# Square passes ahead of the bias pass, logarithms behind both exponentials, in an eight-core attention layer

## The chip, the cores and the metric

One Trainium2 chip, 8 cores, the same program on each. The time is that of the slowest core, in microseconds of the device. Everything is float32.

## The reference

One post-norm layer on x (1 x 2048 x 128), 16 heads of width 64:

```python
q, k, v = heads(x @ qkv_w.T)                 # 16 x 2048 x 64
q, k = rope(q, c, s), rope(k, c, s)
kb = -p * log1p(a * |pos_i - pos_j|)         # p, a per head
attn = softmax(q @ k.T * SCALE + kb)
x = layernorm(x + (attn @ v) @ out_w.T)
x = layernorm(x + x @ sign(ffn_w).T)
```

## The kernel before

Each core has 256 of the 2048 queries (two tiles of 128) and all keys. The attention runs over 16 **units**: unit u is head pair u // 2 with query tile u % 2. A unit has two halves of the keys, so there are 32 **steps** i = 2u and 2u + 1. What happens to a unit:

- `score(i)` (TensorE, line 389): the scores of both heads against 1024 keys, into the one set of four PSUM banks `sc_ps`. It waits until the step before has been biased.
- `bias(i, h)` (vector engine, line 532), here the bias pass: adds head h's distance term from the table `toe`, writes 1024 columns of `prob[u % 2][h]`, and keeps the row minimum. In the odd step `maximum` (line 540) follows. `prob` has two buffers, so the pass waits until the same half of unit u - 2 has been moved out (`moved`, line 530).
- `exponential(u, h)` (ScalarE, line 694), in place over 2048 columns.
- `turn_squares(u, h)` (vector engine, line 554), here the square pass: transposes 32 x 32 squares in place, one head at a time.
- `move(u)` (SyncE's queue, line 265): 16 copies that bring the squares into `pM`, first eight for the first half of the keys (part 0), then eight for the second. It waits for both square passes of the unit and for `times_v(u - 2)`.
- `times_v(u)` (TensorE, line 403): 32 products with v; `copy_output(u)` (ScalarE, line 701) takes the result out of PSUM, `project_out(u)` (TensorE, line 413) multiplies by the output weights, `residual(u, h)` (vector engine, line 573) adds it up.

Beside this the projections of later pairs go on (TensorE lines 353, 356, 360; `empty` on ScalarE, lines 636 to 662), three PSUM banks in turn. Keys and queries of pairs 1 to 7 are rotated by position on GpSimd (lines 335 to 339), with halves swapped by four copies on SyncE's queue, `rotate` (line 231). `rotate(pair)` waits for all of the pair's K and Q blocks to be emptied and for GpSimd's work on the pair before. In the loop SyncE does, for even u, `rotate((u + 6) // 2)` and then `move(u + 2)`, for odd u `move(u + 2)` alone; the last rotation stands in u = 8.

`logarithm(n)` (ScalarE, line 685) makes the table `toe` of head n in one of three buffers. It waits until head n - 3 has been biased for the last time; the bias passes of a pair's first query tile wait for it.

Every engine works through a list in written order. TensorE's in the loop:

```python
for u in range(UNITS):
    times_v(u)
    score(2 * u + 6)
    for job in loop_job[u]:
        project(job)
    project_out(u)
    score(2 * u + 7)
```

The even u has two V and two K blocks in `loop_job[u]`, the odd u also the Q block.

Of the kernel before, what the change touches and what calls it, by code (L numbers as in the profile page):

```python
# [33 lines left out]
UNITS = NPAIR * QT  # L34
# [13 lines left out]
def two_pi_parts():  # L48
# [16 lines left out]
FILL = [  # L65
# [5 lines left out]
]  # L71
# [15 lines left out]
def layer(nc, a):  # L87
    with ExitStack() as ctx:
# [101 lines left out]
        def bank_of(job):  # L190
            return opening_banks[number[job]][:] if job in OPENING else general(job)[:]
# [29 lines left out]
        def keys_of(t, c):  # L221

            return t[:, c // 2, W * (c % 2):W * (c % 2) + W]
# [242 lines left out]
        def _(dve):  # L466
# [40 lines left out]
            for c in range(4):  # L507
                part = (slice(0, P), c // 2, slice(0, W) if c % 2 == 0 else slice(W, HK))
# [7 lines left out]
            def bias(i, h):  # L516
                if i >= STEPS:
                    return
                u, half = i // 2, i % 2
                pair, qt = u // 2, u % 2  # L520
                n = 2 * pair + h
                if qt == 0:
                    if pair:
                        dve.wait_ge(logged, n + 3)
                    else:
                        dve.wait_ge(logged, 2 * half + h + 1)
                dve.wait_ge(scored, i + 1)
                if i >= 4:

                    dve.wait_ge(moved[u % 2][half], 128 * (u // 2))  # L530
                c0 = P * qt + S - HALF * (half + 1)
                vec.tensor_tensor_reduce(prob[u % 2][h][:, HALF * half:HALF * half + HALF],  # L532
                                         sc_ps[:, 2 * h:2 * h + 2].rearrange("p a b -> p (a b)"),
                                         toe[n % TOE_RING][:, c0:c0 + HALF][:, ::-1], 1.0, BIG, ALU.add, ALU.min,
                                         neg_max_h[:, u % 2, h, half:half + 1]).then_inc(biased, 1)

            def maximum(u, h):
                dve.wait_ge(biased, 4 * u + 3 + h)
                n = 2 * (u // 2) + h
                vec.tensor_scalar(neg_max[:, u % 2, h:h + 1], neg_max_h[:, u % 2, h, 0:1],  # L540
                                  neg_max_h[:, u % 2, h, 1:2], p_all[:, n:n + 1], ALU.min, ALU.mult
                                  ).then_inc(max_done, 1)

            def bias_and_maximum(i, h):
                bias(i, h)
                if i % 2 and i < STEPS:
                    maximum(i // 2, h)

            def turn_squares(u, h):

                if u >= UNITS:
                    return
                dve.wait_ge(exp_done, 2 * u + h + 1)
                vec.transpose(prob[u % 2][h], prob[u % 2][h]).then_inc(squares, 1)  # L554

            def invert(u):
                if u >= UNITS:
                    return
                r = u % RING
                dve.wait_ge(exp_done, 2 * u + 2)  # L560
                if u >= RING:
                    dve.wait_ge(y_added, 2 * (u - RING + 1))
                vec.reciprocal(inv_sum[:, r, :], row_sum[:, r, :]).then_inc(inv_done, 1)
# [12 lines left out]

            for h in range(2):
                bias_and_maximum(0, h)
            for u in range(-2, UNITS):
                for part in range(2):  # L580
                    for h in range(2):
                        bias_and_maximum(2 * u + 5 + part, h)
                    turn_squares(u + 2, part)
                invert(u + 2)
                if 0 <= u < UNITS - 1:
                    residual(u, 0)
                    residual(u, 1)
# [30 lines left out]
        def _(act):  # L618
# [7 lines left out]
            def empty(job):  # L626
                n = number[job]
                bank = bank_of(job)
                act.wait_ge(proj_done, n + 1)
                kind = job[0]  # L630
                if kind == "V":
                    pair = job[1]
                    if pair >= V_RING:

                        act.wait_ge(pv_done, 2 * (pair - V_RING) + 2)
                    sca.activation(v_sb[pair % V_RING][:, 4 * job[2]:4 * job[2] + 4].rearrange("p b d -> p (b d)"),  # L636
                                   bank, ACT.Copy).then_inc(proj_out, 1)
                elif kind == "WV":
                    sca.activation(wv[:, BANK * job[1]:BANK * job[1] + BANK], bank, ACT.Copy).then_inc(proj_out, 1)  # L639
                elif kind == "TQ":  # L640
                    sca.activation(rope_t[:, :, :, HALF:HK], bank.rearrange("p (a b w) -> p a b w", a=2, b=2),
                                   ACT.Copy).then_inc(proj_out, 1)
                elif kind in ("TC", "TS"):
                    sca.activation(keys_of(cos_t if kind == "TC" else sin_t, job[1]), bank,
                                   ACT.Copy).then_inc(proj_out, 1)
                else:
                    pair = job[1]
                    to = rot if kind in ("QR", "KR") else raw[pair % K_RING]
                    if kind == "Q" or (kind == "K" and job[2] == 0):
                        if pair >= K_RING:  # L650

                            act.wait_ge(scored, 4 * (pair - K_RING) + 4)
                        if pair == 2:

                            act.wait_ge(proj_done, NO)
                    if kind in ("Q", "QR"):
                        if pair == 0:
                            act.wait_ge(scales, 2)
                        sca.activation(to[:, :, HALF:HK], bank[:, 0:Q].rearrange("p (b w) -> p b w", b=2),
                                       ACT.Copy, scale=q_scale[:, pair:pair + 1]).then_inc(proj_out, 1)  # L660
                    else:
                        sca.activation(keys_of(to, job[2]), bank, ACT.Copy).then_inc(proj_out, 1)  # L662
# [15 lines left out]
            def logarithm(n, c0=0, c1=TOE):  # L678

                if n >= H:  # L680
                    return
                if n >= TOE_RING:

                    act.wait_ge(biased, 8 * ((n - TOE_RING) // 2) + 7 + (n - TOE_RING) % 2)
                sca.activation(toe[n % TOE_RING][:, c0:c1], dist[:, c0:c1], ACT.Ln,  # L685
                               scale=a_all[:, n:n + 1], bias=1.0).then_inc(logged, 1)

            def exponential(u, h):
                if u >= UNITS:
                    return  # L690
                act.wait_ge(max_done, 2 * u + h + 1)
                if u >= RING:
                    act.wait_ge(inv_done, u - RING + 1)
                sca.activation(prob[u % 2][h], prob[u % 2][h], ACT.Exp, bias=neg_max[:, u % 2, h:h + 1],  # L694
                               scale=neg_p[:, 2 * (u // 2) + h:2 * (u // 2) + h + 1], accum_out=row_sum[:, u % RING, h:h + 1]).then_inc(exp_done, 1)

            def copy_output(u):
                act.wait_ge(pv_done, u + 1)
                if u >= 2:
                    act.wait_ge(out_done, 2 * u - 2)  # L700
                sca.activation(o_sb[u % 2][:], o_ps[:, 0:P], ACT.Copy).then_inc(o_copied, 1)  # L701
# [19 lines left out]
                empty(job)  # L721
            exponential(1, 0)
            empty(FILL[3][3])
            logarithm(3)
            exponential(1, 1)
            for job in FILL[3][4:] + FILL[4]:
                empty(job)
            for u in range(UNITS):
                exponential(u + 2, 0)
                copy_output(u)  # L730
                if u % 2:
                    logarithm(u + 4)
                exponential(u + 2, 1)
                for job in loop_job[u]:
                    empty(job)
                if u % 2 == 0:
                    logarithm(u + 4)

            sca.preload_act_table_set("sqrt_and_others")
            for n in range(2):  # L740
# [58 lines left out]
```

## Time and profile before

| | us |
|---|---|
| median of 3 runs | 300.78 (300.32 to 302.17) |
| the profiled execution | 302.69 |
| span of its slowest core, 5 | 300.9 |
| spans of the eight cores | 291.2 to 300.9 |
| TensorE busy on core 5 | 231.5 (77%) |
| vector engine busy | 192.2 (64%) |
| ScalarE busy | 157.3 (52%) |
| GpSimd busy | 116.7 (39%) |

All rows below are of the profiled execution and, where nothing else is said, of core 5. Its times count from the first instruction; about 1.8 us of the execution lie outside the span. A busy share is an average over start, loop and tail.

### The profile page before, as it was taken

The numbers are of one execution on the slowest core, as the hardware profiler recorded it, in microseconds if no ns is written. First come the engines' busy times: TensorE is split into PE (matmuls) and PEld (weight loads), VectorE is DVE, ScalarE is ACT, GpSimd is POOL, SyncE is SP. The second block draws the span as 40 slices with busy tenths as digits, with TensorE's granted clock in tenths as the row PEclk, the third lists the DMA queues.
The fourth block names the chain that finished last, engine by engine and source line by source line (L and its number), as shares of the span: only waits on it lengthen the run. The fifth ranks groups of instructions, "written<-read, shape, count | busy, mean of one in ns | idle before, by whom it ended". The sixth has DMA issues, their size and how long they took to land.

```text
span 300.9 us, 4654 instructions; the slowest of 8 cores (291.2 to 300.9 us)
## 1 busy us (share of the span) xinstructions
PE 231.5 (77%) x1730; PEld 148.6 (49%) x1730; DVE 192.2 (64%) x293; ACT 157.3 (52%) x199; POOL 116.7 (39%) x56
## 2 busy tenths in 40 slices
PE   0889896887791699879985999599749779774572
PEld 0434362264560376437642775286427546364461
DVE  1947667774930888388827893689378988781123
ACT  1079985958381077807780679067806575170021
POOL 0620059508926940693059505950496000000000
PEclk9999997999798599969996999689959999796775
DMA  3995061888358686968895878686977686787700
GB/s 93 240 263 82 11 150 44 209 183 201 80 130 206 149 207 157 215 126 196 181 214 113 190 171 201 150 208 141 220 148 184 154 207 140 166 209 175 168 2 17
DMA packets 27863, 47.43 MB, mean 158 GB/s; under 512 B 5952, under 2 KB 9152, under 8 KB 27072
## 3 DMA queue, kind: packets, MB, share of 16 engines
q1 hardware_dynamic: 26832, 45.39, 66.8%
q10 hardware_dynamic: 1008, 1.74, 2.0%
q8 instruction: 14, 0.23, 0.3%
q14 instruction: 9, 0.07, 0.1%
HBM read 5.16 MB, written 0.13 MB: 18 GB/s over the span
## 4 chain that ended last, share of the span: by engine, by line
PE 32%; SPq 27%; DMA 12%; DVE 11%; issue 6%; ACT 6%; POOL 5%; DVEq 0%; POOLq 0%; ACTq 0%
SPq L265 21%; PE sc_ps L389 10%; PE o_ps L403 9%; DMA pM_t<-prob_t 8%; SPq L231 6%; PE g_ps L356 5%; PE g_ps L360 4%; DVE prob_t L532 3%; DVE prob_t L554 3%; DMA rot_t<-raw_t 2%; POOL raw_t L339 2%; POOL raw_t L335 2%; DMA freq_c_t<-freqs 2%; POOL rot_t L336 2%; ACT raw_t L662 2%
## 5 line engine op out<-in xcount | busy, mean ns | idle before, releaser
L532 DVE CUSTOM_DVE_ANT_0 prob_t<-sc_ps,toe_t 128x1024 f32<-128x1024 f32 x64 | 76.8, 1219 | 55.9 <-DMA pM_t<-prob_t 41.3
L694 ACT ACTIVATE prob_t<-prob_t,neg_max_t,neg_p_t 128x2048 f32<-128x2048 f32 x32 | 66.9, 2092 | 80.1 <-DVE neg_max_t L540 80.1
L389 PE MATMUL sc_ps<-raw_t 64*128 64x512 f32 x256 | 75.4, 713 | 33.4 <-DVE neg_max_h_t L532 33.4
L554 DVE STREAM_TRANSPOSE prob_t<-prob_t 128x2048 f32<-128x2048 f32 x32 | 73.8, 2309 | 15.8 <-ACT prob_t L694 15.8
L403 PEld LDWEIGHTS o_ps<-pM_t,v_t 128*64 128x64 f32 x1024 | 65.3, 154 | 24.2 <-issue 24.2
L335 POOL TENSOR_TENSOR raw_t<-raw_t,rope_t_t 128x1152 f32<-128x1152 f32 x14 | 36.8, 2628 | 103.1 <-DMA rot_t<-raw_t 78.8
L403 PE MATMUL o_ps<-pM_t,v_t 128*64 128x128 f32 x1024 | 69.1, 300 | 8.9 <-DMA pM_t<-prob_t 8.9
L389 PEld LDWEIGHTS sc_ps<-raw_t 64*128 64x128 f32 x256 | 26.6, 215 | 58.2 <-issue 57.5
L360 PEld LDWEIGHTS g_ps<-wv_t,xM_t 128*128 128x128 f32 x256 | 31.3, 191 | 15.6 <-issue 15.6
L339 POOL TENSOR_TENSOR raw_t<-raw_t,rot_t 128x1152 f32<-128x1152 f32 x14 | 36.9, 2639 | 1.1
L336 POOL TENSOR_TENSOR rot_t<-rot_t,rope_t_t 128x1152 f32<-128x1152 f32 x14 | 36.8, 2628 | 0.0
L360 PE MATMUL g_ps<-wv_t,xM_t 128*128 128x128 f32 x256 | 34.2, 281 | 0.0
L685 ACT ACTIVATE toe_t<-dist_t,a_all_t 128x2176 f32<-128x2176 f32 (+2 forms) x18 | 34.0, 1901 | 0.0
L356 PE MATMUL g_ps<-xT_t,wk_t 128*128 128x512 f32 x56 | 28.4, 606 | 2.2 <-ACT wv_t L639 1.5
L636 ACT ACTIVATE v_t<-g_ps 128x512 f32<-128x512 f32 x32 | 18.5, 592 | 7.1 <-PE g_ps L360 7.1
L573 DVE SCALAR_TENSOR_TENSOR y_t<-g_ps,inv_sum_t,y_t 128x128 f32<-128x128 f32 x32 | 10.9, 341 | 16.1 <-PE g_ps L413 15.5
L662 ACT ACTIVATE raw_t<-g_ps 128x512 f32<-128x512 f32 x31 | 18.3, 597 | 5.4 <-PE g_ps L356 5.4
L701 ACT ACTIVATE o_sb_t<-o_ps 128x128 f32<-128x128 f32 x16 | 4.3, 266 | 24.5 <-PE o_ps L403 24.5
L356 PEld LDWEIGHTS g_ps<-xT_t,wk_t 128*128 128x128 f32 x56 | 9.0, 190 | 7.8 <-issue 3.4
L413 PE MATMUL g_ps<-wo_t,o_sb_t 64*128 64x128 f32 x64 | 7.9, 319 | 5.5 <-ACT v_t L636 3.4
L413 PEld LDWEIGHTS g_ps<-wo_t,o_sb_t 64*128 64x128 f32 x64 | 5.0, 184 | 12.0 <-issue 10.5
L540 DVE TENSOR_SCALAR neg_max_t<-neg_max_h_t,p_all_t 128x1 f32<-128x1 f32 x32 | 8.7, 273 | 1.2
(90 smaller groups left out, 108.6 us busy)
## 6 DMA issues: line engine op xcount, KB each, us to landing
pM_t<-prob_t SPq DMA_DIRECT2D x256, 128.0 KB, 2.4
rot_t<-raw_t SPq DMA_DIRECT2D x24, 288.0 KB, 4.3
rot_t<-raw_t SPq DMA_DIRECT2D x8, 144.0 KB, 2.7
xT_t<-xT ACTq DMA_DIRECT2D x4, 256.0 KB, 7.6
dist_t<-distances SPq DMA_DIRECT2D x1, 576.0 KB, 10.7
v_t<-wv SPq DMA_DIRECT2D x2, 256.0 KB, 11.1
dist_t<-distances SPq DMA_DIRECT2D x1, 512.0 KB, 11.7
wo_t<-wo SPq DMA_DIRECT2D x2, 256.0 KB, 12.1
```

What stands on the lines that cost most here:

```text
L265: sp.dma_start(pM[32 * r:32 * r + 32, u % 2, :, i].rearrange("p h n q -> p h (n q)"), prob_all[32 * i:32 * i + 32, u % 2, :, MV * r:MV * r ...
L335: nc.gpsimd.tensor_tensor(r, r, half_of(cos_t, half), ALU.mult).then_inc(pool_step, 1)
L336: nc.gpsimd.tensor_tensor(t, t, half_of(sin_t, half), ALU.mult).then_inc(pool_step, 1)
L339: nc.gpsimd.tensor_tensor(r, r, t, ALU.add).then_inc(k_added, 1)
L356: mm = nc.tensor.matmul(bank, w, xT[:, W * job[2]:W * job[2] + W], start=True, stop=True)
L360: mm = nc.tensor.matmul(bank[:, P * i:P * i + P], xM[:, P * n:P * n + P], wv[:, P * job[1]:P * job[1] + P], start=True, stop=True)
L389: mm = nc.tensor.matmul(sc_ps[:, 2 * h + c], k[rows, qt, HALF:HK], k[rows, half, W * c:W * c + W], start=True, stop=True)
L403: mm = nc.tensor.matmul(o_ps[D * h:D * h + D, 0:P], v_sb[pair % V_RING][:, n, D * h:D * h + D], pM[:, u % 2, h, :, n, :], start=(n == 0), ...
L532: vec.tensor_tensor_reduce(prob[u % 2][h][:, HALF * half:HALF * half + HALF], sc_ps[:, 2 * h:2 * h + 2].rearrange("p a b -> p (a b)"), toe ...
L554: vec.transpose(prob[u % 2][h], prob[u % 2][h]).then_inc(squares, 1)
L685: sca.activation(toe[n % TOE_RING][:, c0:c1], dist[:, c0:c1], ACT.Ln, scale=a_all[:, n:n + 1], bias=1.0).then_inc(logged, 1)
L694: sca.activation(prob[u % 2][h], prob[u % 2][h], ACT.Exp, bias=neg_max[:, u % 2, h:h + 1], scale=neg_p[:, 2 * (u // 2) + h:2 * (u // 2) + ...
```

## The change

Two engines' lists are written in another order; no instruction is added or taken away. On the vector engine, in the loop, both square passes of unit u + 2 come ahead of the bias passes of step 2u + 6 (before: head 0's ahead of them, head 1's behind them). At the start both bias passes of steps 1 and 2 come ahead of unit 0's square passes. On ScalarE the odd u no longer has a logarithm between its two exponentials: one stands behind both, the second behind the emptying of the projections; the even u has none. The first three or four logarithms shift accordingly. SyncE's queue, with the rotation in it, TensorE and GpSimd have the same lists as before.

```diff
@@ -576,11 +576,19 @@
 
             for h in range(2):
                 bias_and_maximum(0, h)
-            for u in range(-2, UNITS):
-                for part in range(2):
-                    for h in range(2):
-                        bias_and_maximum(2 * u + 5 + part, h)
-                    turn_squares(u + 2, part)
+            for i in (1, 2):
+                for h in range(2):
+                    bias_and_maximum(i, h)
+            for h in range(2):
+                turn_squares(0, h)
+            invert(0)
+            for u in range(-1, UNITS):
+                for h in range(2):
+                    bias_and_maximum(2 * u + 5, h)
+                for h in range(2):
+                    turn_squares(u + 2, h)
+                for h in range(2):
+                    bias_and_maximum(2 * u + 6, h)
                 invert(u + 2)
                 if 0 <= u < UNITS - 1:
                     residual(u, 0)
@@ -721,20 +729,23 @@
                 empty(job)
             exponential(1, 0)
             empty(FILL[3][3])
+            exponential(1, 1)
             logarithm(3)
-            exponential(1, 1)
-            for job in FILL[3][4:] + FILL[4]:
+            for job in FILL[3][4:]:
                 empty(job)
+            for job in FILL[4]:
+                empty(job)
+            logarithm(4)
             for u in range(UNITS):
                 exponential(u + 2, 0)
                 copy_output(u)
+                exponential(u + 2, 1)
                 if u % 2:
                     logarithm(u + 4)
-                exponential(u + 2, 1)
                 for job in loop_job[u]:
                     empty(job)
-                if u % 2 == 0:
-                    logarithm(u + 4)
+                if u % 2:
+                    logarithm(u + 5)
 
             sca.preload_act_table_set("sqrt_and_others")
             for n in range(2):
```

## Rows read from the trace of the kernel before

**Rows 1.** The cores; span and mean granted clock.

```profile
core 3: 291.2 us, clock 0.916
...
core 5: 300.9 us, clock 0.885
```

**Rows 2.** Page, part 4: the chain that ended last, by engine.

```profile
PE 32%; SPq 27%; DMA 12%; DVE 11%; issue 6%; ACT 6%; POOL 5%; DVEq 0%; POOLq 0%; ACTq 0%
```

**Rows 3.** The chain in order of time; columns start us, us, what.

```profile
148.50 1.32 SPq L265
...
154.19 4.59 DMA pM_t<-prob_t
...
161.47 3.78 PE sc_ps L389 x8
165.25 4.49 PE o_ps L403 x64
169.74 1.92 PE sc_ps L389 x8
...
175.40 0.61 ACT raw_t L662
```

**Rows 4.** Timeline of SyncE's queue from 28 us on; start us, us, what, count.

```profile
61.37 3.44 SPq L231 DMA_DIRECT2D rot_t<-raw_t  x4
...
114.76 3.61 SPq L231 DMA_DIRECT2D rot_t<-raw_t  x4
...
144.97 3.44 SPq L231 DMA_DIRECT2D rot_t<-raw_t  x4
148.50 25.82 SPq L265 DMA_DIRECT2D pM_t<-prob_t  x32
...
206.60 3.63 SPq L231 DMA_DIRECT2D rot_t<-raw_t  x4
210.33 72.48 SPq L265 DMA_DIRECT2D pM_t<-prob_t  x96
```

**Rows 5.** Timeline of the vector engine, one pair; in brackets idle before, releaser.

```profile
142.95 2.31 DVE L554 STREAM_TRANSPOSE prob_t<-prob_t 128x2048 f32<-128x2048 f32 x1
...
158.94 1.23 DVE L532 CUSTOM_DVE_ANT_0 prob_t<-sc_ps,toe_t 128x1024 f32<-128x1024 f32 x1 [6.34 <-DMA pM_t<-prob_t]
...
161.24 2.31 DVE L554 STREAM_TRANSPOSE prob_t<-prob_t 128x2048 f32<-128x2048 f32 x1
```

**Rows 6.** Timeline of TensorE, core 5.

```profile
144.56 1.89 PE L389 MATMUL sc_ps<-raw_t 64*128 64x512 f32 x8
146.38 3.71 PE L403 MATMUL o_ps<-pM_t,v_t 128*64 128x128 f32 x64
...
222.02 3.44 PE L389 MATMUL sc_ps<-raw_t 64*128 64x512 f32 x8 [4.77 <-DVE neg_max_h_t L532]
...
234.44 1.99 PE L389 MATMUL sc_ps<-raw_t 64*128 64x512 f32 x8 [1.01 <-DVE neg_max_h_t L532]
```

**Rows 7.** Timeline of all engines, the start.

```profile
45.17 1.19 DVE L532 CUSTOM_DVE_ANT_0 prob_t<-sc_ps,toe_t 128x1024 f32<-128x1024 f32 x1
...
47.66 3.58 PE L389 MATMUL sc_ps<-raw_t 64*128 64x512 f32 x8 [2.43 <-DVE neg_max_h_t L532]
...
54.12 2.09 ACT L694 ACTIVATE prob_t<-prob_t,neg_max_t,neg_p_t 128x2048 f32<-128x2048 f32 x1
```

**Rows 8.** Timeline of ScalarE, one pair.

```profile
138.91 2.09 ACT L694 ACTIVATE prob_t<-prob_t,neg_max_t,neg_p_t 128x2048 f32<-128x2048 f32 x1
...
150.32 2.10 ACT L685 ACTIVATE toe_t<-dist_t,a_all_t 128x2176 f32<-128x2176 f32 x1
```

**Rows 9.** Timeline of TensorE, core 1.

```profile
257.21 3.52 PE L389 MATMUL sc_ps<-raw_t 64*128 64x512 f32 x8 [2.20 <-DVE neg_max_h_t L532]
```

**Rows 10.** Timeline of TensorE, core 3.

```profile
186.16 1.99 PE L389 MATMUL sc_ps<-raw_t 64*128 64x512 f32 x8 [2.99 <-DVE neg_max_h_t L532]
```

**Rows 11.** Timeline of the vector engine, the tail.

```profile
259.11 2.31 DVE L554 STREAM_TRANSPOSE prob_t<-prob_t 128x2048 f32<-128x2048 f32 x1
```

## The prediction

> **What bounds the kernel now.** I read the spans of the cores first: the slowest core is 5 with 300.9 us, the fastest core 3 with 291.2, on the same program; the granted clock is what differs, 0.885 against 0.916 [rows 1]. The profiled execution took 302.69 us, 1.8 above core 5's span and 1.9 above the median of the runs shown, 300.78. The page's shares of the chain that ended last come second: PE 32% and SyncE's issuing 27%, the vector engine only 11% [rows 2]. No single engine is full, so the order of hand-overs decides.
>
> Third is that chain in order of time, over one pair of units in the loop [rows 3]. Call R the start of a rotation's four copies on SyncE's queue. From R = 144.97 [rows 4]: 3.53 us for the rotation, then the move of unit 6 starts at 148.50 (so u = 4 in the formulas); its first eight copies (the first part) take 5.69; the eighth lands after 4.59; both heads' bias passes end 2.5 later; score(2u+9) takes 3.78, times_v 4.49, the next score 1.92, the projections 3.74, and emptying the last K block 0.61, when the next rotation may start, at 176.02. Together 31.05 us. The squares (the 32x32 transposes) are not in that list. The even unit's second square pass ends at 145.2 [rows 5], when the queue is still in the rotation until 148.50, so the move doesn't wait for it. The odd unit's second square pass comes after a bias pass that waited 6.34 us for the first part of the move; it ends at 163.5, and only then can the odd unit's move start [rows 5]. The two moves and a wait between them fill 25.82 us behind the rotation [rows 4].
>
> Fourth, PE's clock. The score that follows that wait runs at the lower of the two clocks (1.2 GHz instead of 2.4), 3.78 us instead of 1.92, and most of times_v with it, 4.49 instead of 3.65 [rows 3, 6]: 2.7 us per pair, on the chain. PE was idle for 4.03 us ahead of it; the idle time before the same score at other pairs of this core is 2.9 to 4.8.
>
> **The change, part by part.** Nothing is added or removed: 64 bias passes, 32 square passes, 16 logarithms, and the SyncE queue as it was. Only orders on the vector engine and ScalarE change.
>
> *The start.* Today bias pass 2 stands behind the first square pass, which waits for an exponential, so it begins at 45.17 although its scores are there at 42.4; score(3) then begins at 47.66 after 2.43 us idle and takes 3.58 [rows 7]. After the change bias pass 2 runs 42.5 to 44.8, score(3) 45.2 to 47.2, the two squares of unit 0 still end at about 49.3 (2 x 2.25 behind 44.8), and bias pass 3 follows at 49.4 instead of 51.28. ScalarE has emptied its three blocks at 50.8, because PE delivers them 4 us earlier, so exponential(1,0) starts at about 50.9 instead of 54.12 [rows 7]. From there to the rotation of pair 2 ScalarE has the same list, exponential, empty, exponential, logarithm, empty, in another order and of the same length. The rotation moves from 61.37 to 58.2: 3.2 us. GpSimd's pair 1, which it also waits for, is done by then. Every R after it follows through the same chain, so the gain is kept; on this core 3.1 us. Of these, 3.58 - 1.99 = 1.6 us are core 5's own bad luck with the clock in score(3); a core where it ran at full clock gains the other 1.6.
>
> *Even unit.* Exponential(u+2,1) starts at 138.91, behind the copy that waits for times_v, and ends at 141.0 [rows 8], so the second square pass runs 141.1 to 143.3, ahead of the bias passes, which end at 145.7 instead of 142.95 [rows 5]. The move doesn't gain, as the rotation is in front of it. The delay goes on: score(2u+7) starts 1.3 us later than at 144.56, times_v(u+1) 1.3 later than at 146.38, and ends at 151.4 [rows 6]. The odd unit's exponentials end at 151.5 and, with no logarithm between them any more (2.1 us [rows 8]), at 153.9 in spite of the delay. Its second square pass ends at 156.3. The bias pass behind it waits for the move's first part until 158.94 anyway [rows 5]. So the delay is covered with 2.6 us left; without that cover it would be paid in full, 2.8 us per pair.
>
> *Odd unit.* Its squares are ready 7 us sooner (156.3 against 163.5), so the odd move follows the even one at once, at 159.7 at the latest, and SyncE is free at about R + 25 instead of R + 29. But the next R waits for the K blocks, not for SyncE. On this core that gain is not paid out, except where the chain gets shorter by something else.
>
> *The logarithms* stand behind both exponentials and before and behind the emptying. The first ends at 155.9, three us ahead of its user at 158.94; the second at 160.9, before the next exponential, which cannot start until the score of 161.47 is computed and biased. They push the emptying of the odd unit from 154.4 to 155.9, so the projections, which wait for banks, and the output projection end at about R + 14.3 rather than R + 12.2. That is cost in name only: PE waits there for the score at R + 16.5. The two logarithms of a pair keep their buffers' order; number 4 moves to the idle time before 65.7. Cost: nothing.
>
> *What this does to the clock.* PE's one idle stretch before the score, 2.9 to 4.8 us, is cut by the 1.3 us shift and the later projections to some 1.0 to 2.2. In the trace 1.01 us idle left a score at 1.99 [rows 6], 2.20 on core 1 made it 3.52 [rows 9], and on core 3 even 2.99 left it at 1.99 [rows 10]. Over all eight cores 19 scores stand behind an idle time from 1.01 to 2.20 us, and 6 of them took over 2.4 us; behind 2.6 to 4.8 (4.77 made 3.44 [rows 6]) nearly all did. I take it that of the three intervals from the rotation of pair 4 to that of pair 7 (114.76 to 206.60, 91.84 us [rows 4]) one keeps its fall. With none, an interval is 28.4 less the shorter landing of the other pairs, some 27.9: 83.7, a gain of 8.1; with one fall 5.4; with three nothing. For this SyncE must keep up: rotation 3.5 and 32 copies of 0.63 with two slow ones, 25 us, which it does now that the odd move doesn't wait. In today's order it would not: the odd move ends at R + 29.
>
> The Trainium skill, in "TensorE: Matmul & The Clock Gate", section "HAM oscillation — how this bites in real kernels", says that a loop whose TensorE waits each time round for data has its clock throttled again on every turn, and that one should restructure so that it stays warm. By that, with the wait still in the loop, each pair would keep its fall, which is the first rival's time. The trace agrees for core 5, where all of these scores came out over 3.4 us, and disagrees on core 3, where one of them, behind 2.99 us, did not [rows 10].
>
> *The tail* (no rotations after 210.33, 96 copies in 72.48 us [rows 4]). Now one square pass per unit stands before the bias pass, and a new loop closes: second square 2.25, two bias passes 2.4, score 2.0, times_v 3.7, copy and exponential 2.4 (the copy stands before the exponential in ScalarE's list and waits for times_v): 12.7 us with semaphores. Today's spacing is nearly that, 72.48 / 6 = 12.1 us, through SyncE's queue. Walked from the last rotation: squares of unit 11 end at 217.7, but its move can't start before SyncE is free at 221.6 (224.1 today); those of 12, 13, 14, 15 end at 232.4, 245.1, 257.8 and 270.5, against 236.5, 248.65, 261.4 today (the last of them in [rows 11]), and a last move that starts at 272.7 (210.33 + 72.48 less 16 x 0.63). The end would be 2.3 us earlier with a full clock. PE idles about 2.5 us ahead of each of the scores in this order, so some fall; each costs 1.6. Taking one or two, the tail gives nothing: bounds 2.3 saved and 4 lost (all four fall).
>
> **Sum.** 302.69 - 3.1 - 5.4 - 0 = 294.2 in the profiled execution, 1.9 less by the median: 292.3. As 1.6 us of core 5's first term is its own bad luck, another core may be the slowest then, so I give half of it back: 293.0. Its own range, by the bounds, is 288 to 297.5.
>
> **Rivals.** (1) *The clock falls in every pair all the same.* Then the loop gives nothing, the start 3.1 and the tail nothing: 297.7. For: a gap remains; against: gaps of 1 to 2 us mostly went unpunished. (2) *The square pass before the bias pass becomes the bound: slower.* Where PE's clock falls in the new loop too (score and part of times_v, 1.6 + 1.0), a unit takes 15.3 us, two of them 30.6. It decides from the point where a unit needs more than half a pair's interval, 13.95 us, that is from one fall per unit. The loop then gives back its gain, and the tail loses 4 x 2.6 - 2.3 = 8.1: 300.8 - 3.1 + 8.1 = 305.8. For: this loop has only 1.3 us slack per unit and the delayed scores make a second idle spot of 1.1 us in each even unit; against: 1.1 us is short. (3) *No fall at all*: 300.8 - 3.1 - 8.1 - 2.3 = 287.3. (4) *The change does nothing*: the squares weren't on the chain, and what the start gains is lost at pair 2, where SyncE's rotation also waits for GpSimd's work on the pair before: 300.8. Against it: each link there starts from the rotation.
>
> **Chances.** Forecast 0.48, rival (1) 0.20, (2) 0.10, (3) 0.13, (4) 0.09. A difference of 1%, 3 us, is about what a measurement of this kernel tells from none. Rival (1) lies on that border and is halved. Faster by over 1%: 0.48 + 0.10 + 0.13 = 0.71. Within: 0.10 + 0.09, and a little of (2) = 0.20. Slower: 0.09. The range takes rivals (1), (4) and most of (3): 287.0 to 301.0.
>
> **What would show it.** Right: the rotation of pair 2 about 3 us earlier (2 on others) and score(3) without 2.4 us idle; both moves of a pair without a gap; the wait of ScalarE's exponentials shorter in odd units; the score after the long wait at 1.99 us in most pairs, idle before it under 2.2; R to R 28 us. Wrong: 3.78 us at these scores, R to R still 30 to 31, or the bias pass of the odd unit starting straight behind the square pass instead of behind the DMA; in the tail, moves 13 to 15 us apart.

## The result, and the profile after

The changed kernel took 304.52 us (median of 4 runs, 304.06 to 305.25) against 300.55 of the kernel before: ratio 1.0136 [1.0078, 1.0195]. Measured again, both on one chip, it was 302.0 against 300.69: 1.0045 [1.0008, 1.0082]. It is slower, not faster, and lies outside my range of 287 to 301. In the first pair the changed kernel's profile also has stretches at a granted clock of 0.81, and the one of before has none (the last section); so the rows below come from the second pair, after_again and before_again, where both kernels show full and half clock only. Times in us are medians of all executions, ratios and their 95% intervals use only those in the faster of the chip's two states, so the two can differ a little. Its slowest core is 3.

First the spans and the page's shares of the chain that ended last. Against [rows 1, 2]:

```profile
core 1: 295.6 us, clock 0.911
...
core 3: 300.3 us, clock 0.903
...
```

```profile
PE 38%; SPq 20%; DVE 11%; DMA 10%; issue 9%; POOL 5%; ACT 4%; DVEq 0%; ACTq 0%; POOLq 0%
```

SyncE's issuing fell from 27% of the chain to 20, the part of the moves (line 265) from 20.5 to 15.1; TensorE rose from 32 to 38. So the change took some of the moves' issuing off the chain, as meant, and put TensorE there instead.

The timeline of SyncE's queue, to be laid beside [rows 4] (start, us, what, count):

```profile
47.60 10.12 SPq L265 DMA_DIRECT2D pM_t<-prob_t  x16
57.82 3.44 SPq L231 DMA_DIRECT2D rot_t<-raw_t  x4
...
111.10 3.43 SPq L231 DMA_DIRECT2D rot_t<-raw_t  x4
...
139.95 3.44 SPq L231 DMA_DIRECT2D rot_t<-raw_t  x4
143.49 23.43 SPq L265 DMA_DIRECT2D pM_t<-prob_t  x32
...
199.52 3.44 SPq L231 DMA_DIRECT2D rot_t<-raw_t  x4
203.06 80.04 SPq L265 DMA_DIRECT2D pM_t<-prob_t  x96
```

Two moves of a pair fill 23.43 us where it was 25.82: the odd one follows at once. From pair 4 to pair 7 it is 88.42 us on this core, where [rows 4] had 91.84. But the last 96 copies take 80.04 us instead of 72.48. The loss is in the tail.

The windows of the same core say it in one line each (stretch, its length, busy us of PE, PEld, DVE, ACT, POOL with counts, then the granted clock, the DMA share and GB/s):

```profile
110.00:200.00 90.00, 76.48 (x636) 49.45 (x634) 64.53 (x93) 53.97 (x65) 47.06 (x18) 0.96 0.80 180
200.00:297.00 97.00, 68.33 (x634) 49.29 (x634) 55.83 (x96) 36.36 (x45) 15.66 (x6) 0.84 0.62 144
```

and for the kernel before, run again on that chip, its loop on core 4:

```profile
110.00:204.00 94.00, 81.39 (x642) 52.36 (x643) 64.74 (x93) 54.58 (x66) 46.95 (x18) 0.89 0.80 176
```

The clock in the loop went from 0.89 to 0.96: the gain in the clock that I had forecast is there. For the tail, TensorE's timeline, scores and times_v only:

```profile
231.13 3.46 PE L389 MATMUL sc_ps<-raw_t 64*128 64x512 f32 x8 [2.84 <-DVE neg_max_h_t L532]
234.52 3.89 PE L403 MATMUL o_ps<-pM_t,v_t 128*64 128x128 f32 x64
...
245.57 3.46 PE L389 MATMUL sc_ps<-raw_t 64*128 64x512 f32 x8 [1.64 <-DVE neg_max_h_t L532]
...
259.93 3.78 PE L389 MATMUL sc_ps<-raw_t 64*128 64x512 f32 x8 [2.93 <-DVE neg_max_h_t L532]
263.64 4.67 PE L403 MATMUL o_ps<-pM_t,v_t 128*64 128x128 f32 x64
```

Three idle stretches, three scores at the lower clock, 14.4 us apart. The chain of waits between two of them, in order of time:

```profile
228.64 1.18 DVE prob_t L532
...
229.84 1.14 DVE prob_t L532
...
231.13 3.46 PE sc_ps L389 x8
234.59 3.85 PE o_ps L403 x64
...
238.63 2.18 ACT prob_t L702 x2
...
243.08 0.91 DVE prob_t L532
```

This is the closed loop that I had walked in the prediction: bias passes, score, times_v, exponential, squares (238.43 to 243.16 on the vector engine, which the chain shows as the exponential and issue), bias passes. SyncE's queue is nowhere in it. The walk had 12.7 us for a turn; it takes 14.4, and 15.5 the last time.

Medians over the eight cores of each profile, by stage: to the rotation of pair 2 (R2), from there to that of pair 4, from pair 4 to pair 7 (the loop, [rows 4] had 91.84 on core 5), and from there to the end (the tail). The last column is the time's ratio to the kernel before, measured with it, and its interval. "a" marks the two chips on which long stretches were granted at 0.81 (132 to 228 us on most cores); there the kernel before, of which no profile was taken, had a mean clock of 0.81 to 0.85 too.

| kernel | R2 | R2–R4 | loop | tail | ratio |
|---|---|---|---|---|---|
| before, first | 58.3 | 53.4 | 91.4 | 94.4 | |
| before_again | 58.4 | 53.5 | 88.9 | 94.1 | |
| changed, first | 58.0 | 53.7 | 85.8 | 99.7 | 1.0136 [1.0078, 1.0195] |
| after_again | 57.7 | 53.1 | 86.0 | 100.1 | 1.0045 [1.0008, 1.0082] |
| tail_old_2 | 57.7 | 53.5 | 86.6 | 94.6 | 0.9886 [0.9868, 0.9904] |
| loop_only | 58.8 | 53.4 | 86.1 | 94.5 | 0.994 [0.9904, 0.9976] |
| vector_only | 58.0 | 53.2 | 86.8 | 102.4 | 1.0107 [1.0082, 1.0131] |
| warm_fit | 57.8 | 53.4 | 86.0 | 94.3 | 0.9861 [0.9797, 0.9926] |
| warm_more | 57.4 | 52.7 | 85.9 | 92.4 | 0.9758 [0.9713, 0.9802] |
| tail_old, a | 58.0 | 54.8 | 91.5 | 94.9 | 1.0028 [0.9986, 1.007] |
| tail_new, a | 58.7 | 53.9 | 90.5 | 98.4 | 1.0199 [1.0103, 1.0296] |
| tail_new_2, a | 61.0 | 55.0 | 91.1 | 100.6 | 1.0194 [1.0128, 1.0259] |
| start_only, a | 59.1 | 55.1 | 91.7 | 94.7 | 0.9953 [0.9913, 0.9993] |
| start_only_2, a | 58.3 | 54.9 | 89.9 | 94.2 | 303.2 / 305.38 us |
| warm_tail, a | 58.0 | 55.2 | 92.0 | 104.1 | 1.0259 [1.0119, 1.04] |

### The profile page after: what moved, and what is told of

Same layout as the page of the kernel before. It is cut to its first block, busy times and chain, and to the rows that moved or that the text cites. A ratio compares the mean times of both kernels' runs of the same rounds, so it can differ in the third digit from the quotient of the medians.

```text
span 303.0 us, 4654 instructions; the slowest of 8 cores (293.7 to 303.0 us)
## 1 busy us (share of the span) xinstructions
PE 236.3 (78%) x1730; PEld 149.6 (49%) x1730; DVE 192.3 (63%) x293; ACT 157.8 (52%) x199; POOL 116.2 (38%) x56
## 4 chain that ended last, share of the span: by engine, by line
PE 54%; DVE 14%; issue 9%; SPq 7%; ACT 7%; DMA 6%; DVEq 1%; ACTq 0%
PE sc_ps L389 19%; PE o_ps L403 17%; DVE prob_t L532 9%; SPq L265 6%; PE g_ps L356 6%; PE g_ps L360 6%; ACT prob_t L702 4%; DVE prob_t L554 3%; DMA pM_t<-prob_t 3%; DMA xqT_t<-xqT 3%; PE g_ps L413 1%; ACT raw_t L670 1%; SPq L231 1%; PE sc_ps L356 1%; PE sc_ps L425 1%
## 5 line engine op out<-in xcount | busy, mean ns | idle before, releaser
L532 DVE CUSTOM_DVE_ANT_0 prob_t<-sc_ps,toe_t 128x1024 f32<-128x1024 f32 x64 | 76.7, 1216 | 58.2 <-PE sc_ps L389 37.1
L389 PE MATMUL sc_ps<-raw_t 64*128 64x512 f32 x256 | 76.2, 718 | 32.6 <-DVE neg_max_h_t L532 32.6
L403 PEld LDWEIGHTS o_ps<-pM_t,v_t 128*64 128x64 f32 x1024 | 62.1, 149 | 25.3 <-issue 25.2
L403 PE MATMUL o_ps<-pM_t,v_t 128*64 128x128 f32 x1024 | 65.9, 292 | 8.8 <-DMA pM_t<-prob_t 8.8
L389 PEld LDWEIGHTS sc_ps<-raw_t 64*128 64x128 f32 x256 | 26.5, 210 | 57.4 <-issue 56.5
L360 PEld LDWEIGHTS g_ps<-wv_t,xM_t 128*128 128x128 f32 x256 | 34.3, 207 | 17.0 <-issue 17.0
L360 PE MATMUL g_ps<-wv_t,xM_t 128*128 128x128 f32 x256 | 37.3, 298 | 0.0
L356 PE MATMUL g_ps<-xT_t,wk_t 128*128 128x512 f32 x56 | 32.2, 679 | 1.7 <-ACT wv_t L647 1.5
L356 PEld LDWEIGHTS g_ps<-xT_t,wk_t 128*128 128x128 f32 x56 | 10.1, 213 | 7.4 <-issue 4.5
L353 PE MATMUL sc_ps<-xqT_t,raw_t 128*128 128x256 f32 x4 | 2.0, 667 | 10.8 <-DMA xqT_t<-xqT 10.8
## 6 DMA issues: line engine op xcount, KB each, us to landing
v_t<-wv SPq DMA_DIRECT2D x2, 256.0 KB, 12.7
```

Of the source, the lines that this page charges most:

```text
L356: mm = nc.tensor.matmul(bank, w, xT[:, W * job[2]:W * job[2] + W], start=True, stop=True)
L360: mm = nc.tensor.matmul(bank[:, P * i:P * i + P], xM[:, P * n:P * n + P], wv[:, P * job[1]:P * job[1] + P], start=True, stop=True)
L389: mm = nc.tensor.matmul(sc_ps[:, 2 * h + c], k[rows, qt, HALF:HK], k[rows, half, W * c:W * c + W], start=True, stop=True)
L403: mm = nc.tensor.matmul(o_ps[D * h:D * h + D, 0:P], v_sb[pair % V_RING][:, n, D * h:D * h + D], pM[:, u % 2, h, :, n, :], start=(n == 0), ...
```

## The experiments

**Which part costs: the tail in the old order.** The changed kernel, but from u = 10 on with head 1's square pass behind the bias passes again and the logarithm between the exponentials.

```diff
-                for h in range(2):
-                    turn_squares(u + 2, h)
+                turn_squares(u + 2, 0)        # both only where u >= 10
                 for h in range(2):
                     bias_and_maximum(2 * u + 6, h)
+                turn_squares(u + 2, 1)
```

> The changed kernel with the order of before in the units u of 10 and up (vector engine and the last logarithm), the new order ahead of that. Tail theory: the new order costs 5 to 7 us behind the last rotation and gained about as much in the loop, so this kernel keeps the gain and loses the cost: 294 to 297 us against 300.5 of before. Rival, the clock theory: the changed kernel is slower because TensorE is granted a lower clock all along (0.85 to 0.88 instead of 0.89 to 0.90), wherever the order is new; then this stays within 1.5 us of the changed kernel's 304.5, or at least above 301. The stretch from the last rotation to the end should be 92 to 95 us by the tail theory, 98 to 100 by the rival.

Measured on a chip of kind a: 304.22 us against 304.74, 1.0028 [0.9986, 1.007]. The tail came back to 94.9, yet the loop stood at 91.5 and gained nothing: start_only, with before's order there, has 91.7 on the same chip. The windows of core 4 say why:

```profile
100.00:145.00 45.00, 44.04 (x334) 28.98 (x334) 32.82 (x46) 24.95 (x30) 20.49 (x8) 0.81 0.76 168
```

TensorE is busy 44.04 of 45 us. At that clock there is hardly any idle time left for the change to shorten. So the same kernel was run on another chip:

> The kernel of tail_old once more, on another chip: its first run had TensorE at the middle clock value (0.81) for most of the time. If start and loop gain what the profiles with a free clock show (1.2 and 3.0 us) and the old tail costs nothing, 0.985 to 0.99 of before; with the middle value in the records again, 1.00 as at first.

296.71 us against 300.11: 0.9886 [0.9868, 0.9904]; loop 86.6, tail 94.6. Start and loop together are worth 1.1%, and only the tail turns the sign.

**The tail alone.** The kernel before with the new orders only where u >= 10 (the edit above, the other way round).

> The kernel before with the new order only in the units u of 10 and up. Tail theory: the stretch behind the last rotation grows by 5 to 7 us and nothing else changes: 305 to 308 us, above the changed kernel itself (304.5). Clock theory: only a fifth of the kernel has the new order, so at most 1 to 2 us more than before: 301 to 303.

310.3 us against 304.74: 1.0199 [1.0103, 1.0296]; tail 98.4. Again, on the other chip of kind a:

> tail_new once more, for a free clock. Tail theory: the stretch behind the last rotation 99 to 101 us against 94, so 1.015 to 1.02 of before. If the first run's 2% came with the middle clock value only: below 1.01.

311.02 against 305.38: 1.0194 [1.0128, 1.0259]; tail 100.6. The two agree: the tail's order alone costs 2% there. It doesn't need the half clock for that: on cores 2, 3, 6 and 7 of the first profile all three tail scores ran at 0.81, 13.9 us apart, and the tail took 95.9 to 98.5 us. Core 2:

```profile
232.97 2.39 PE L389 MATMUL sc_ps<-raw_t 64*128 64x512 f32 x8 [2.00 <-DVE neg_max_h_t L532]
...
246.88 2.39 PE L389 MATMUL sc_ps<-raw_t 64*128 64x512 f32 x8 [1.57 <-DVE neg_max_h_t L532]
```

Tail_old, with the old order and these scores at 0.81 too on six cores of the same chip, took 92.5 to 95.6 on them. So the new order also loses at 0.81, some 3 us, and not only at the half clock that is looked at below.

**The start alone, the loop alone, and both kernels again.** `start_only` has the three bias steps ahead of unit 0's squares and exponential(1, 1) ahead of logarithm 3, with before's order from unit 1 on:

```diff
+            for i in (1, 2):
+                for h in range(2):
+                    bias_and_maximum(i, h)
+            for h in range(2):
+                turn_squares(0, h)
```

> The kernel before with the new order only at the start: bias pass 2 ahead of unit 0's square passes, exponential(1,1) ahead of logarithm 3. My prediction's first step: score(3) starts 2.4 us sooner and the rotation of pair 2 comes 1.6 to 3.1 us sooner: 297.7 to 299.2. Rival: the rotation is already held by SyncE's queue, which issues the move of unit 0 until then (47.6 to 57.7 us), so nothing is gained however early the blocks are there: 300 to 301, with the rotation still right behind that move.

> start_only once more, for a free clock. The parts add up if start (about -0.4%), loop (-0.6%) and tail (+1.6%) give the whole change's +0.5 to +1.4%: so 0.994 to 0.998. My first step's 3.1 us would be 0.990.

303.17 against 304.74, 0.9953 [0.9913, 0.9993], and 303.2 against 305.38. Half a per cent, where I had 1%. As the rival of the first expectation had it, the rotation of pair 2 starts 0.1 us behind unit 0's move on all eight cores of both profiles (medians 59.1 and 58.3). The stage that the half per cent comes from isn't shown, as these chips have no profile of before.

`loop_only` has the new orders where 0 <= u < 10, and before's at start and tail.

> The kernel before with the new order only in units 0 to 9, start and tail as before. My prediction's step: 5.4 us less (the score after the wait no longer at half clock), 295 to 297 on a chip with a free clock. Rival: at the middle clock value TensorE's own work fills the interval (about 28 us of 30), the wait that the order shortens is not there, and the delayed score of the even unit costs its 1.3 us a pair: 1.00 to 1.01 of before, with the stretch between the rotations of pairs 4 and 7 at 90 to 92 us in both.

298.86 against 300.69: 0.994 [0.9904, 0.9976], loop 86.1, where before_again on that chip had 88.9.

> The kernel before, for a profile on this chip. If the clock's middle value 0.81 is the chip's doing, it is here too, the scores take 2.39 us where they took 1.99, and an interval from rotation to rotation is about the same as in the changed kernel, since TensorE has little idle time left in it. If the value belongs to the new order, this profile has only 1 and 0.5, as the first one had.

> The changed kernel once more, so that it has the same chip and the same hours as the parts of it. If start (-0.5%), loop and tail (+2.0%) add up, the ratio to before lies between 1.01 and 1.025. From the last rotation to the end: 96.5 to 101 us. Its granted clock has three values in the records of the first look (1, 0.81, 0.5); if 0.81 is the chip's doing and not this kernel's, the kernel before shows it here in the same share.

These two give the sum on one chip. In medians of the cores it is start -0.7, up to pair 4 -0.4, loop -2.9, tail +6.0. Medians don't add up; the means over the cores do: -0.8, -0.5, -3.2 and +5.6, together +1.1, and the measured times differ by 1.3 (302.0 and 300.69). In the first pair the means are -0.5, +0.4, -4.3 and +5.0, together +0.7, where the measured times differ by 4.0. Start, loop and tail have the same signs there, but most of that difference isn't accounted for: the time is that of the slowest core, and those two profiles are one execution each.

**Is the tail's cost its order or its clock?** `warm_tail` is the changed kernel with seven further products ahead of each of the three tail scores; `warm_fit` has four, two and four, cut to the idle time. They write PSUM columns that nothing reads.

```diff
                 project_out(u)
+                if 10 <= u < UNITS - 3:
+                    for _ in range(2 if u % 2 else 4):     # warm_tail: 7
+                        nc.tensor.matmul(o_ps[:, P:], wo[:, 0, :], xT[:, 0:BANK - P], start=True, stop=True)
                 score(2 * u + 7)
```

> The changed kernel with seven products added per unit into unused columns of a PSUM bank, ahead of the second score of units 10 to 12, where TensorE idles 1.6 to 2.9 us; they leave the result as it is. If the tail's loss is the lower clock behind those idle times, three scores fall from 3.5 to 2.0 us and the tail gets 3 to 5 us shorter: 300 to 302. If the loss is the order itself (square pass, bias pass, score, square pass), with the clock only a bystander, the time stays at 304 to 305. If the added products are in the way, it gets longer.

314.65 against 304.74: 1.0259 [1.0119, 1.04]. TensorE's timeline, core 4:

```profile
231.60 4.78 PE L457 MATMUL o_ps<-xT_t,wo_t 128*128 128x384 f32 x14
236.31 1.99 PE L389 MATMUL sc_ps<-raw_t 64*128 64x512 f32 x8
```

The score is at 1.99, as wanted, but a group takes 4.78 us where 1.6 to 2.9 were idle: the three scores stand 15.8 and 14.6 us apart, where after_again has 14.4. On cores 3 and 5, whose three scores took 1.99 as well, the tail took 99.3 and 99.4, much as after_again's 100.1: the length takes what the clock gives. On cores 0 and 1, where the same groups ran at 0.81 and took 5.80, it was 109. (The changed kernel itself wasn't run on this chip.) Cut to size:

> The changed kernel with four added products in units 10 and 12 and two in unit 11 (0.68 us each at full clock, so 2.7 and 1.4 us), into unused columns, in place of idle times of 2.84 and 1.64 us; seven of them took 4.8 us and held the clock up, but lasted longer than the idle time. If the half clock of the scores behind these idle times is what the tail pays beyond its order, the scores take 1.99 to 2.4 us and the time is 3 to 4.5 us below the changed kernel on the same chip. If the clock falls all the same, nothing or a loss.

295.75 against 300.69: 0.9861 [0.9797, 0.9926]. The same timeline, core 5:

```profile
225.25 2.85 PE L457 MATMUL o_ps<-xT_t,wo_t 128*128 128x384 f32 x8
228.25 1.99 PE L389 MATMUL sc_ps<-raw_t 64*128 64x512 f32 x8 [0.15 <-DVE neg_max_h_t L535]
...
239.33 1.56 PE L457 MATMUL o_ps<-xT_t,wo_t 128*128 128x384 f32 x4
241.04 1.99 PE L389 MATMUL sc_ps<-raw_t 64*128 64x512 f32 x8 [0.15 <-DVE neg_max_h_t L535]
...
253.92 1.99 PE L389 MATMUL sc_ps<-raw_t 64*128 64x512 f32 x8 [0.15 <-DVE neg_max_h_t L535]
```

The scores stand 12.8 and 12.9 us apart, my walk's 12.7, and the tail takes 94.3. After_again, without the products, had 100.1 on the same chip, before_again 94.1. So with these scores at full clock the new order costs nothing against the old; the loss, 5.8 us, is the half clock after idle time that the order makes. The old order hardly makes it: of before_again's 24 scores in the same places 4 fell. The kernel before with such products wasn't run.

The Trainium skill, "TensorE: Matmul & The Clock Gate", section "HAM oscillation — how this bites in real kernels", says that a loop whose TensorE waits for data long enough in each turn is throttled again in every turn. In this tail the trace agrees: 24 of after_again's 24 tail scores behind idle time took 3.21 to 3.79 us. In the loop it doesn't: 9 of 23 scores that stand behind 1.38 to 2.87 us of idle time between the rotations of pairs 4 and 7 took over 2.4.

**More of the same.** `warm_more` puts products into other idle stretches too: 11 in unit 1, 5, 4, 2, 4, 2 and 7 in units 9 to 14.

```diff
+            fill_in = {1: 11, 9: 5, 10: 4, 11: 2, 12: 4, 13: 2, 14: 7}
```

> warm_fit with added products also where TensorE waits elsewhere: 11 in unit 1 (an idle time of 9 us), 5 in unit 9 (4.4), 2 in unit 13 (1.6), 7 in unit 14 (5.3). If the half clock behind an idle time is what these places pay, score and times_v behind them fall from 3.4 to 3.8 and 4.4 to 6.5 us to 1.99 and 3.71: 1.5 + 0.8 in unit 1, 1.8 in unit 9, 1.7 and 2.8 at the two last times_v: 5 to 8 us below warm_fit if all lie on the chain, 2 to 4 if only the last ones do. If it is the products' company that costs, no gain.

292.3 against 300.11: 0.9758 [0.9713, 0.9802]. By the ratios, on two chips, that is 1.0% or 3 us below warm_fit, the smaller of the two gains expected. The tail came to 92.4. In unit 1 it missed; core 4:

```profile
86.77 7.36 PE L458 MATMUL o_ps<-xT_t,wo_t 128*128 128x384 f32 x22
96.85 2.42 PE L389 MATMUL sc_ps<-raw_t 64*128 64x512 f32 x8 [2.71 <-POOL raw_t L339]
99.19 4.91 PE L403 MATMUL o_ps<-pM_t,v_t 128*64 128x128 f32 x64
```

The wait there is for GpSimd's rotation and longer than the products; behind the 2.71 us that remain, times_v takes 4.91 instead of 3.71.

**What the logarithms' place is worth.** `vector_only` is the changed kernel with before's ScalarE list.

```diff
                 copy_output(u)
+                if u % 2:
+                    logarithm(u + 4)
                 exponential(u + 2, 1)
```

> Only the vector engine's new order; ScalarE's list as before, with a logarithm between the exponentials of the odd unit. If the tail's cost is the square pass ahead of the bias pass, it is here whole, and in the units with a logarithm (odd u) the second square pass comes 2.1 us later still: the stretch behind the last rotation is 100 to 103 us and the time 1 to 3 us above the changed kernel. If the logarithms' new places are what costs, this is faster than the changed kernel.

303.68 against 300.11: 1.0107 [1.0082, 1.0131], tail 102.4. The vector engine on core 1:

```profile
206.15 2.31 DVE L554 STREAM_TRANSPOSE prob_t<-prob_t 128x2048 f32<-128x2048 f32 x1 [0.80 <-ACT prob_t L702]
210.39 2.31 DVE L554 STREAM_TRANSPOSE prob_t<-prob_t 128x2048 f32<-128x2048 f32 x1 [1.93 <-ACT prob_t L702]
```

The 2.1 us logarithm sits between the exponentials, so the second square pass of an odd unit stands 1.93 us idle, and in the new order the bias passes stand behind it. Against after_again, on another chip but also at full and half clock only, moving the logarithms is worth 2.3 us in the tail (102.4 to 100.1) and 0.8 in the loop.

**A version that beats both: the rotation off SyncE's queue.** In the queue the rotation (3.44 us) still stands ahead of each even move. `rot_pool_tail_old` is tail_old with the rotations of pairs 2 to 7 issued by GpSimd, which needs their result, on a semaphore of their own; `rot_pool_start` is the same with before's squares; `rot_pool_warm` adds products to the former ({9: 2, 12: 3, 13: 4, 14: 7}).

```diff
-                if u % 2 == 0 and (u + 6) // 2 < NPAIR:
-                    rotate(sp, (u + 6) // 2)
...
                     elif half == 0:
-                        pool.wait_ge(proj_out, all_keys_out(pair))
+                        rotate(pool, pair)
```

> The kernel of tail_old with the rotations of pairs 2 to 7 issued from GpSimd's queue, not SyncE's. If the rotation in front of the even unit's move is what holds the loop (3.5 us of issuing behind the last K block, then the move), the early squares are now of use: the move starts 1.5 to 3.5 us sooner per pair, and the stretch from pair 4 to the last move shortens by 5 to 10 us: 0.95 to 0.97 of before. Rival: copies issued by GpSimd take longer to issue and land, and GpSimd works 15.8 us per pair behind them; or the two queues' copies get into each other's way: 0.98 to 1.01.

283.92 against 300.11: 0.9448 [0.9428, 0.9468]; tail_old itself had 296.71 on this chip, so moving the rotations is worth 12.8 us of it. On core 3, SyncE's queue:

```profile
46.98 210.31 SPq L266 DMA_DIRECT2D pM_t<-prob_t  x256
```

GpSimd's timeline:

```profile
81.06 2.00 POOL L232 DMA_DIRECT2D rot_t<-raw_t  x4 [0.57 <-POOL raw_t L337]
```

and what SyncE's queue waits for (us in total, times, longest):

```profile
SPq L266 <- DVE prob_t L552: 18.5, 9, 6.1
```

All 256 copies pass in 210.31 us, and the last is issued at 257.29 (at 264.65 on core 4, the slowest), where [rows 4] end the moves at 282.81 and after_again at 283.10. GpSimd issues four copies in 2.0 us. The Trainium skill, "DMA: Bandwidth & Descriptors", section "Issuing engines are not separate DMA queues", says that spreading copies over engines saves the issuing time only. In this case that counts: SyncE's issuing was 27% of before's chain [rows 2], of which 6.1% was the rotations (line 231).

> Order of before in loop and tail, new order at the start only, and the rotations of pairs 2 to 7 issued by GpSimd. If the rotation in SyncE's queue is the only thing between the squares and the time, the loop's order is now worth something: this kernel is 1 to 3% slower than rot_pool_tail_old (0.945 of before), whose odd move can start 4 to 7 us sooner. If taking the rotation away is all that counts, the two are equal within 0.5%.

298.46 against 305.38: 0.9736 [0.9664, 0.9809], on a chip of kind a, where start_only_2 had 303.2: moving the rotations is worth 4.7 us there. SyncE waits for the squares almost twice as long; core 3 again:

```profile
SPq L266 <- DVE prob_t L552: 34.7, 14, 6.8
```

That suggests that the early squares are worth more once the rotation is gone (0.945 against 0.974), but the two ran on different chips, and gains shrink at 0.81; it isn't settled.

> rot_pool_tail_old with added products where TensorE still waits: 2 in unit 9, 3 in unit 12, 4 in unit 13, 7 in unit 14. Behind these idle times two scores took 3.5 to 3.7 us and the two last times_v 5.3 and 6.5; with the clock held up 1.99 and 3.71: the last times_v alone is surely on the path, 2.8 us, the others perhaps: 0.93 to 0.937 of before. If the clock falls all the same: 0.945.

283.71 against 305.38: 0.9283 [0.9222, 0.9345], the fastest against its own neighbour. The comparison with rot_pool_tail_old across two chips leaves open what the products add.

## Why the prediction was wrong

- **The step that failed is the tail, taken as 0.** It was +6.0 us (94.1 to 100.1; first pair of profiles 94.4 to 99.7). I had walked the new loop rightly, 12.7 us at full clock, seen that TensorE idles about 2.5 us ahead of each score, and then took "one or two" falls. All fell, 24 of 24 on eight cores of after_again, 22 of 24 in the changed kernel's first profile. In after_again's rows the three scores cost 1.47, 1.47 and 1.79 more than 1.99, and two times_v 0.18 and 0.96 more than 3.71: 5.9 us. My row for leniency, 1.99 behind 2.99 us idle [rows 10], was the only one at full clock among before's 33 scores behind 2.6 to 4.8 us (two more took 2.42), and the 19 scores that I counted stood behind 2.2 us at most. Two of the new tail's three spots idle for 2.84 and 2.93 us, and my own text said that behind 2.6 and more nearly all fall. My own bound of +4 had priced the scores alone and set 2.3 saved against them. The sign of being wrong that I had named for the tail, moves 13 to 15 us apart, is what came.
- **That 2.3 did not exist.** I had unit 12's squares end 25.8 us behind the last rotation. With all three later scores at full clock (warm_fit, core 5) they end at 225.84, 28.2 behind it, because the score of 213.63 takes 3.72 behind 4.02 us of idle time, which my walk ran at full clock although the same score of before had fallen too [rows 6]. From there on the walk holds: 66.7 instead of 63.9 for unit 15. With these three at full clock it is 94.3 against 94.1, no gain.
- **The loop was right in kind and in count, wrong in size.** I said that one of three intervals keeps its fall: in the changed kernel 8 of 24 had one (a score over 2.6 us) in the first profile and 7 of 24 in the second, where before had 22 of 24 in both. I forecast 86.4 us for the stretch; it was 85.8 and 86.0. The size was off in what I subtracted from: 91.84 is the slowest core of one execution. The medians before were 91.4 and 88.9, so the gain was 5.6 and 2.9, and 0.6% of the time for loop_only. An interval with a fall is 1.4 to 1.9 us longer (29.74 against 28.37 in after_again, 30.0 against 28.15 in before_again), not the 2.7 I used, since part of it lies beside the moves.
- **The start was mis-sized: 3.1 forecast, 0.7 measured.** Score(3) does start without its wait (43.54, at 1.99 us), and exponential(1, 0) at 49.09 instead of 54.12. But I had taken the release of the rotation of pair 2 from the K blocks alone, and passed over what stands ahead of it in SyncE's own queue: the 16 copies of unit 0's move, 47.60 + 10.12 = 57.72, and the rotation starts at 57.82. It had been so in before's profile too, on core 3:

```profile
47.93 10.11 SPq L265 DMA_DIRECT2D pM_t<-prob_t  x16
58.14 3.44 SPq L231 DMA_DIRECT2D rot_t<-raw_t  x4
```

  Core 5, with 1.5 us between the two (59.88 and 61.37), was an exception that only core 6 shared, and I gave back only 0.7 for it. That the rotation came at 57.8, near my 58.2, is luck: another wait set it.
- **The covers held.** The even unit's delay stayed hidden (score(2u+7) behind 1.11 us idle at 1.99), both moves of a pair run without a gap, and the bias pass of the odd unit still waits for the move's first part, only shorter than the 6.34 of [rows 5]. After_again, the vector engine:

```profile
146.64 4.55 DVE L554 STREAM_TRANSPOSE prob_t<-prob_t 128x2048 f32<-128x2048 f32 x2 [0.81 <-ACT prob_t L702]
...
154.13 1.22 DVE L532 CUSTOM_DVE_ANT_0 prob_t<-sc_ps,toe_t 128x1024 f32<-128x1024 f32 x1 [2.94 <-DMA pM_t<-prob_t]
```
- **The rivals.** Rival 2 named the mechanism that won, in the tail only: it gave +8.1 there and 15.3 us per unit; it was +6.0 and 14.4 to 15.5. It had 0.10, because I tied it to the loop giving back its gain as well, and the loop kept it. Even priced by stage my own figures, start -3.1, loop -5.4 and rival 2's tail +8.1, come to -0.4, no change; the measured sign needs the smaller start and loop as well, -0.7 and -2.9 against +6.0.

## What to carry to other kernels

When a reordering lets one stage shed a wait, walk every other stage that the same list runs through, and price each idle spot that it makes on TensorE at the lower clock: here 1.6 to 2.9 us of idle time cost 1.5 to 2.8 more behind it. Take stage times as medians over the cores, not from the slowest one, and before a wait is said to end earlier, look at what is queued ahead of the waiter on its own engine. Where idle time can't be removed, spare products that fit inside it hold the clock (0.986 and 0.976 here); products longer than the gap gave nothing (a tail of 99.3 to 109 us against 100.1).

## What the runs showed of the hardware that I had not expected

**A third granted clock.** Besides full and half, 0.81 was granted for long stretches. In tail_old's profile core 4 had it for 181.8 us of its 298.2, in the changed kernel's first profile each core for 58 to 79 us, in before_again and after_again none. It isn't the chip alone: on the chip where tail_old_2, vector_only and warm_more have none in their profiles, rot_pool_tail_old has it on four cores, for 106.9 to 156.4 us. And it comes in pairs of cores: there 0 and 1 (156.4 and 154.0 us) and 4 and 5 (106.9 and 108.7), while 2, 3, 6 and 7 have none. Scores then take 2.39 us and times_v 4.43 (tail_old, core 4):

```profile
161.42 4.43 PE L403 MATMUL o_ps<-pM_t,v_t 128*64 128x128 f32 x64
165.78 2.39 PE L389 MATMUL sc_ps<-raw_t 64*128 64x512 f32 x8
```

A kernel whose TensorE is 77% busy at full and half clock is then nearly bound by it in the loop (44.04 of 45 us above), and the edit that shortens waits there showed nothing. What sets off the 0.81 was not tried.

**The same idle time, two outcomes.** In after_again all 8 tail scores behind 1.64 us of idle time took 3.21 to 3.79 us, while in its loop the five behind 1.63 to 1.75 took 1.99. What the engine did just before differs. In the tail another idle stretch of 1.13 us ends only 2.1 us ahead of the score, with 0.49 us of products between the two (core 3):

```profile
243.44 0.49 PE L413 MATMUL g_ps<-wo_t,o_sb_t 64*128 64x128 f32 x4 [1.13 <-ACT v_t L644]
245.57 3.46 PE L389 MATMUL sc_ps<-raw_t 64*128 64x512 f32 x8 [1.64 <-DVE neg_max_h_t L532]
```

Together they are 2.77 us, close to the 2.84 and 2.93 of the other two spots; ahead of the five in the loop it is 0.35 us. So neighbouring idle stretches have to be looked at together. That isn't all of it: in the changed kernel's first profile one of these tail scores took 1.99 (core 2), and a loop score behind 1.68 us, with 0.35 before it, took 3.61 (core 6). Why is open.
